# Weight statistics and quantisation of a ternary feed-forward layer, moved from the projections into attention

### What is the reference?

```
xn = layernorm(x)
q, k, v = xn @ wq.T + bq, xn @ wk.T + bk, xn @ wv.T + bv    # 32 heads of 64, RoPE on q and k
s  = causal_softmax(q k^T / 8) v, joined, @ wo.T + bo
quantize(w) = clip(round(w / (mean(|w|) + 1e-8)), -1, 1)
h  = sigmoid(xn @ quantize(w1).T) * (xn @ quantize(w2).T)    # w1, w2: 5632 x 2048
g  = silu(h @ quantize(w3).T)                                # w3: 2048 x 5632
out = x + s * g
```

### Which lines change?

- Gamma jobs are no longer emitted in the layernorm and projection stages, nor are quantisation jobs: both are emitted in attention alone. The gamma loads go from ScalarE's DMA queue to GpSimd's.
- emit_tail first emits gamma jobs one at a time; as soon as a matrix's threshold is known, each gamma job is followed by one quantisation job. Repacking and w3 jobs come after these, as before.
- 12 jobs instead of 8 follow every 12 score tiles, and 4 instead of 3 each tile of the output projection.
- Each matrix has a threshold step of its own (emit_p2_m), which sums over the partitions by a store to HBM and a load into one partition, and spreads the result by another store and load, instead of by two matmuls.

```diff
-            tl = P.dma("sq", gch[b][:, 0:cw], src, waits=[t_gred[b]])
+            tl = P.dma("sw", gch[b][:, 0:cw], src, waits=[t_gred[b]])
...
+            for m_ in range(3):
+                if gj_i == gbnd[m_]:
+                    t_gam_m[m_] = t_gam_last
...
-        emit_gamma_some(14)
...
+    def emit_p2_m(mi):
...
+        t_csl = P.emit("dve", (lambda a0, a1, m: lambda e: e.tensor_reduce(
+            gacc[:, NGJ + m:NGJ + m + 1], gacc[:, a0:a1], AX.X, ALU.add))(
+                c0, c1, mi), waits=[t_gam_m[mi]])
+        t_st1 = P.dma("sw", hbm_p2.ap()[mi:mi + 1, 0:128],
+                      gacc[:, NGJ + mi:NGJ + mi + 1], waits=[t_csl])
+        t_ld1 = P.dma("sw", p2sc[0:1, 0:128], hbm_p2.ap()[mi:mi + 1, 0:128],
+                      waits=[t_st1, p2_state["rd"]])
+        t_rd = P.emit("dve", (lambda m: lambda e: e.tensor_reduce(
+            p2sc[0:1, 256 + m:257 + m], p2sc[0:1, 0:128], AX.X, ALU.add))(mi),
+            waits=[t_ld1])
...
+        t_st2 = P.dma("sw", hbm_p2.ap()[3 + mi:4 + mi, 0:128],
+                      p2sc[0:1, 128:256], waits=[t_bc])
+        p2_state["bc"] = t_st2
+        t_ld2 = P.dma("sw", thv[:, mi:mi + 1], hbm_p2.ap()[3 + mi:4 + mi, 0:128],
+                      waits=[t_st2])
+        t_nv = P.emit("dve", (lambda m: lambda e: e.tensor_scalar_mul(
+            nthv[:, m:m + 1], thv[:, m:m + 1], -1.0))(mi), waits=[t_ld2])
...
-            gi = "qkv".index(mat) * OC + oc
-            if gi < 2:
-                emit_gamma_some(30)
-            elif gi == 2:
-                emit_gamma_some(10 ** 9)
-                emit_p2()
-                p2_done[0] = True
-            else:
-                emit_quant_some(10)
+            pass
...
     def emit_tail(k):
         left = k
         while left > 0:
+            for mi in range(3):
+                if not p2m_done[mi] and gj_i >= gbnd[mi]:
+                    emit_p2_m(mi)
+                    p2m_done[mi] = True
             if gj_i < len(gamma_jobs):
-                emit_gamma_some(min(left, len(gamma_jobs) - gj_i))
-                left = 0
...
+                emit_gamma_some(1)
+                left -= 1
+                if (left > 0 and qj_i < len(quant_jobs)
+                        and p2m_done[quant_jobs[qj_i][0]]):
+                    emit_quant_some(1)
+                    left -= 1
+                continue
...
         if job_tick % 12 == 0:
-            emit_tail(8)
+            emit_tail(12)
...
-            emit_tail(3)
+            emit_tail(4)
```

More of the change, by code:

```diff
@@ L164, in build_nc @@
     xnT_sc = nc.dram_tensor("xnT_sc", [D, L], BF16, kind=KI)
+    hbm_p2 = nc.dram_tensor("hbm_p2", [6, 128], F32, kind="Internal")
     q_sc = nc.dram_tensor("q_sc", [L, D], BF16, kind=KI)
@@ L253, in build_nc @@
     t_gam_last = None
+    t_gam_m = [None, None, None]
     def emit_gamma_some(k):
@@ L337, in emit_ln @@
         t_ln_last[:] = [t_xc, t_sq]
-        emit_gamma_some(14)
-    es2p = contextlib.ExitStack()
+    p2sc = nc.alloc_sbuf_tensor_at("p2sc", [1, 384], F32,
+                                   offset=B_OFF + B_SZ - 2 * GW * 4 - 2048)
+    ones1 = nc.alloc_sbuf_tensor_at("ones1", [1, 128], F32,
+                                    offset=B_OFF + B_SZ - 2 * GW * 4 - 512)
     t_thv = []
[L343 to L372, removed]
@@ new lines, in build_nc @@
+    p2_state = {"ones": None, "rd": None, "bc": None}
+    def emit_p2_m(mi):
+        rows, width = ((H, D), (H, D), (D, H))[mi]
+        c0 = 0 if mi == 0 else gbnd[mi - 1]
+        c1 = gbnd[mi]
+        if p2_state["ones"] is None:
+            p2_state["ones"] = P.emit("dve", lambda e: e.memset(ones1[0:1, :], 1.0))
+        t_csl = P.emit("dve", (lambda a0, a1, m: lambda e: e.tensor_reduce(
[8 more added lines that the diff above has]
+            waits=[t_ld1])
+        p2_state["rd"] = t_rd
+        t_th = P.emit("dve", (lambda m, ne: lambda e: e.tensor_scalar(
+            th_t[0:1, m:m + 1], p2sc[0:1, 256 + m:257 + m], 0.5 / ne, 0.5e-8,
+            ALU.mult, ALU.add))(mi, rows * width), waits=[t_rd])
+        t_bc = P.emit("dve", (lambda m: lambda e: e.tensor_scalar(
+            p2sc[0:1, 128:256], ones1[0:1, :], th_t[0:1, m:m + 1], 0.0,
+            ALU.mult, ALU.add))(mi),
+            waits=[t_th, p2_state["ones"], p2_state["bc"]])
+        t_st2 = P.dma("sw", hbm_p2.ap()[3 + mi:4 + mi, 0:128],
[5 more added lines that the diff above has]
+            nthv[:, m:m + 1], thv[:, m:m + 1], -1.0))(mi), waits=[t_ld2])
+        t_thv.append((t_ld2, t_nv))
@@ L442, in emit_quant_some @@
             qj_i += 1
-    p2_done = [False]
     t_wXT_free = [None, None]
@@ L725, in emit_repack_some @@
             rp_i += 1
+    p2m_done = [False, False, False]
     def emit_tail(k):
@@ L729, in emit_tail @@
         while left > 0:
+            for mi in range(3):
+                if not p2m_done[mi] and gj_i >= gbnd[mi]:
+                    emit_p2_m(mi)
+                    p2m_done[mi] = True
             if gj_i < len(gamma_jobs):
-                emit_gamma_some(min(left, len(gamma_jobs) - gj_i))
-                left = 0
[L733 to L736, removed]
+                emit_gamma_some(1)
[5 more added lines that the diff above has]
+                continue
+            if qj_i < len(quant_jobs):
+                if not p2m_done[quant_jobs[qj_i][0]]:
+                    return
                 n0 = qj_i
@@ L739, in emit_tail @@
                 left -= qj_i - n0
-            elif rp_i < len(repack_jobs):
+                continue
+            if rp_i < len(repack_jobs):
                 n0 = rp_i
@@ L743, in emit_tail @@
                 left -= rp_i - n0
-            elif w3_i < len(w3jobs):
+                continue
+            if w3_i < len(w3jobs):
+                if not p2m_done[2]:
+                    return
                 n0 = w3_i
@@ L747, in emit_tail @@
                 left -= w3_i - n0
-            else:
-                return
+                continue
+            return
     t_qt = [None, None, None]
@@ L945, in build_nc @@
     t_p5_dve = P.tok("dve")
-    while qj_i < len(quant_jobs) or rp_i < len(repack_jobs):
+    while (gj_i < len(gamma_jobs) or not all(p2m_done)
+           or qj_i < len(quant_jobs) or rp_i < len(repack_jobs)):
         emit_tail(8)
```

### Where does the old version spend its time?

One profiled execution on the slowest core, in us unless ns is written; L12 is line 12 of the kernel. 1 busy time (PEld: TensorE's weight loads), 2 busy tenths in 40 slices (PEclk: granted clock), 3 DMA queues, 4 the chain that ended last, 5 costly groups with the idle time before them and its releaser, 6 DMA issues.

```text
span 8062.8 us, 51104 instructions; the slowest of 8 cores (7985.7 to 8062.8 us)
## 1 busy us (share of the span) xinstructions
PE 4276.8 (53%) x15760; PEld 1494.5 (19%) x15760; DVE 2543.2 (32%) x3595; ACT 1349.6 (17%) x1656; POOL 893.9 (11%) x1440
## 2 busy tenths in 40 slices
PE   0011114555464333460222266666989977799966
PEld 0000001222121000010000011111434433344422
DVE  0154445555323444440333344443111111111111
ACT  0000001222101333330222233332000000000000
POOL 0000003444100111111000011000000001100011
PEclk9855557777786555555555555555999988899988
DMA  9755564343423333588222265001233222322232
GB/s 111 141 162 179 170 170 116 83 100 85 105 65 82 98 94 102 132 195 197 93 85 88 79 140 118 11 0 24 56 105 80 77 81 88 103 74 74 78 109 79
DMA packets 738445, 811.38 MB, mean 101 GB/s; under 512 B 507904, under 2 KB 577920, under 8 KB 735104
## 3 DMA queue, kind: packets, MB, share of 16 engines
q0 software_dynamic: 93376, 360.79, 17.2%
q1 hardware_dynamic: 596416, 300.49, 15.9%
q10 hardware_dynamic: 48384, 146.82, 6.1%
HBM read 533.23 MB, written 222.30 MB: 94 GB/s over the span
## 4 chain that ended last, share of the span: by engine, by line
PE 41%; DMA 25%; DVE 18%; issue 6%; SPq 4%; ACT 3%; another core or an unknown queue 1%; POOL 1%; DVEq 0%; ACTq 0%; POOLq 0%
PE p L1091 8%; PE p L1022 8%; PE p L1034 7%; DMA gch<-w 7%; PE psc L846 6%; PE psS L806 5%; DVE rcs L852 5%; SPq L97 4%; DMA w3ch<-w 4%; PE pqkv L486 3%; DMA w1q<-q2c 3%; PE ps L922 3%; DVE q2c L434 2%; DMA w2q<-q2c 2%; DVE gacc L263 2%
## 5 line engine op out<-in xcount | busy, mean ns | idle before, releaser
L846 PE MATMUL psc<-expb,VBUF 128*65 128x512 bf16 x1280 | 675.4, 630 | 738.1 <-ACT expb L814 452.7
L814 ACT ACTIVATE expb<-psS,negm 128x1024 bf16<-128x1024 f32 x640 | 709.1, 1113 | 1143.9 <-PE psS L806 1143.9
L486 PE MATMUL pqkv<-wXT,XNT 128*128 128x512 bf16 x3072 | 760.0, 404 | 113.5 <-ACT qe L498 97.1
L1091 PE MATMUL p<-w3b,HIDT 128*128 128x512 bf16 x2816 | 627.2, 387 | 238.7 <-DMA w3b<-w3qT 238.7
L1022 PE MATMUL p<-XNT,w12b 128*128 128x512 bf16 x2816 | 641.0, 381 | 63.9 <-issue 37.3
L806 PE MATMUL psS<-qtb,ktb 64*128 64x512 bf16 x1280 | 659.1, 617 | 17.0 <-DMA ktb<-k_sc 17.0
L1034 PE MATMUL p<-XNT,w12b 128*128 128x512 bf16 x2816 | 636.5, 379 | 1.8 <-DMA w12b<-w2qT 1.8
L854 PE MATMUL psbc<-rcs,ones 1*64 1x512 bf16 x128 | 76.8, 600 | 948.0 <-DVE rcs L852 948.0
L321 PE MATMUL pstr<-id_sb,xcb 128*128 128x128 bf16 x256 | 29.8, 309 | 1002.8 <-DVE xcb L308 1002.8
L852 DVE RECIPROCAL rcs<-psc 1x512 bf16<-1x512 f32 x128 | 429.5, 3355 | 264.6 <-PE psc L846 263.5
L263 DVE TENSOR_REDUCE gacc<-gch 128x1 f32<-128x1024 f32 (+1 forms) x272 | 321.6, 1187 | 457.0 <-DMA gch<-w 456.7
(11 more groups left out here) (107 smaller groups left out, 3086.7 us busy)
## 6 DMA issues: line engine op xcount, KB each, us to landing
gch<-w ACTq DMA_DIRECT2D x256, 512.0 KB, 4.5
dch<-w POOLq DMA_DIRECT2D x176, 512.0 KB, 4.5
w3ch<-w POOLq DMA_DIRECT2D x64, 704.0 KB, 5.1
w3b<-w3qT SPq DMA_DIRECT2D x16, 2816.0 KB, 19.1
w1q<-q2c POOLq DMA_DIRECT2D x88, 256.0 KB, 2.4
w2q<-q2c POOLq DMA_DIRECT2D x88, 256.0 KB, 2.3
w1qT<-rpb POOLq DMA_DIRECT2D x32, 704.0 KB, 6.1
w2qT<-rpb POOLq DMA_DIRECT2D x32, 704.0 KB, 6.6
```

The lines of the kernel that those rows point to most:

```text
L486: P.emit("pe", (lambda pp, dtt, ltt, wbb: lambda e: e.matmul(pp[:, :], XNT[:, dtt * L + ltt * 128:dtt * L + ltt * 128 + 128], wXT[wbb][:, ...
L814: t_exp = P.emit("act", (lambda ps_, ex_, gl, nn: lambda e: e.activation(ex_[:, 0:gl * 512], ps_[:, 0:gl * 512], AF.Exp, bias=negm[:, nn:n ...
L846: t_cm = P.emit("pe", (lambda vs, ex_, jj, st, sp: lambda e: e.matmul(psc[:, :], vs, ex_[:, jj * 512:(jj + 1) * 512], start=st, stop=sp))( ...
L1091: lambda e: e.matmul(pp[:, l4 * 512:(l4 + 1) * 512], HIDT[:, ht_ * 1024 + ltl_ * 128: ht_ * 1024 + ltl_ * 128 + 128], w3b[hh][:, hl * 512: ...
```

### What were the times without the change?

| What | Value |
|---|---|
| Time, median of 2 runs | 8181.15 us (8042.62 and 8319.67) |
| Profiled execution, its own time | 8064.35 us |
| Span of its slowest core (core 6) | 8062.8 us |
| Busy TensorE / VectorE / ScalarE / GpSimd | 53% / 32% / 17% / 11% of the span |
| Side jobs' share of the chain that ended last: gamma loads, w3 loads, stores of quantised w1 | 7%, 4%, 3% |
| Gamma load of 512 KB, issue to landing, median of 256 | 4.5 us |
| DMA busy until 300 us (casts of the projection weights) | 99 to 100% |

### What did the forecast say?

The prediction took in-order VectorE waiting for DMA as the bound: 8,064 - 1,030 removed before attention + 1,280 added in attention + 235 for thresholds and longer runs = 8,550 us, range 8,300 to 8,780; slower by over 2% 0.83.

### What happened to the run time?

Change in run time: +4.4%.

| | before | after |
|---|---|---|
| Median of the timed runs | 8090.65 us (8042.62 to 8374.6, 10 runs) | 8563.56 us (8411.23 to 8914.72, 11 runs) |
| Ratio | | 1.0441, 95% interval [1.0406, 1.0477] |
| Span of the profiled execution's slowest core | 8062.8 us (core 6) | 8524.9 us (core 7) |

The change makes the kernel slower by 4.4%. The ratio leaves out executions in which one die of the chip ran at a lower clock than the other, so it is smaller than the ratio of the two medians, and the profiled execution after, 8526.41 us at a mean granted clock of 0.68, is itself about 115 us longer than the quickest one (8411.23 us at 0.69).

A forecast was written before the change was run, and what follows sets the result against it.

The forecast's parts named there:

- Removed before attention: Layernorm and projections: side jobs leave in-order VectorE; 495 us layernorm gammas, 135 further gammas, about 400 quantisation jobs, together about 1,030 us.
- The gammas as a whole: Gamma jobs leaving the stages before attention: 495 us in the layernorm stretch and 135 us for 48 further gammas.
- the jobs were priced at 400: Between the projections: removing the 90 quantisation jobs there saves about 400 us.
- 88 gamma jobs alone in attention: Attention: 88 gammas, 12 a call with two loads ahead, cost about 31 us a call, 230 us in all.
- The pairs: Attention: gamma and quantisation jobs alternate, whole load latency in the chain; 8.9 us a pair, 48 a call, 30 calls, 1,430 us.
- The 86 quantisation jobs that stood in attention before: Attention before the change: these jobs cost about 4.4 us net each, 380 us, set against the added cost.
- Thresholds through HBM: Three thresholds that pass through HBM add an estimated 35 us.
- Longer runs of the other jobs: Longer runs of the repacking and w3 jobs, some now beside the output projection, add an estimated 200 us.
- The way it gave for the time to end on the other side: Attention: gamma load hides behind the job's store, a pair costs at most 5.07 us, attention gains about 720, time near 7,990.
- had bandwidth been the limit: Rival in the follow-ups: shared DMA or HBM bandwidth slows the loads; issuing them earlier changes nothing, about 8,500 us; no chance given.
- GpSimd's queue slow: Rival in the follow-ups: loads from GpSimd's queue are slow in themselves; earlier issue gains under 100 us; no chance given.

### Why was the prediction right?

The main cause: moving the side jobs shortened the stages up to attention by 1131 us and lengthened attention by 1417 us. In attention a gamma job (load 512 KB of a weight, sum its absolute values on VectorE) and a quantisation job followed each other by turns. Each gamma load was issued only after the store of the quantisation job before it, and VectorE, which takes its instructions in order, stood still for the whole load: a pair of jobs took 9.5 us, 6.3 of them waiting for that load. With the same loads issued one job earlier, and nothing else altered, a pair took 5.1 us, that stretch of attention was 553 us shorter, and the kernel took 7970.13 us, which is 0.9825 of the kernel before (interval [0.9686, 0.9964]) instead of 1.0441. Attention was then still 821 us longer than before (3842 us), but that is less than the stages ahead of it had gained. What made the change a loss is therefore neither the moved work itself nor memory bandwidth, but the order of issue.

Point by point, what was forecast and what the traces show. A call is the group of 12 side jobs behind every 12 score tiles. Time lost to side jobs in a stretch of attention is the stretch less 3.0 us for each score tile done in it, since 200 score tiles passed undisturbed in the 600 us from 5000 to 5600 us before, 36 us for 12; these losses are estimates.

- **Removed before attention: forecast 1,030 us, measured 1131.** The layernorm tiles return every 21.3 us instead of 53.1 (first to last centred tile, 337.9 to 1134.1 us before, 340.0 to 659.2 after), 509 us over 16 tiles where 495 were forecast. The gammas as a whole gave 606 us (630 forecast): that much later attention starts when they alone are put back. The rest, 525 us, belongs to the 90 quantisation jobs and the old threshold step; the jobs were priced at 400, and this is the term that was too small.
- **88 gamma jobs alone in attention: forecast 230 us, measured about 225.** They take the stretch from 1450.4 to the first quantisation at 1981.3, in which 96 score tiles pass. That leaves 243 us, 18 of them for the first threshold.
- **The pairs: forecast 8.9 us each (the terms given for it add up to 8.75), 48 us a call and 1,430 us in all; measured about 1,325.** One took 9.5 us in the stretch shown, so the mechanism was right; the sum was too high. The stretch of 2396 us passes 351 score tiles, which leaves 1,343 us, 17 of them for the second threshold. The 30 calls occupied VectorE for 1,469 us (51 us in the call from 2468.75 to 2519.94), no less than forecast, but the score tiles between two calls took only 32 us on average (33 from 2435.91 to 2468.75) instead of 36: part of a call's tiles had passed TensorE and ScalarE while VectorE waited. The step that failed is the assumption that no attention work passes beside a call.
- **The 86 quantisation jobs that stood in attention before: credited 380, measured about 365** (2581.7 to 3349.6 us, less 134 score tiles).
- **Thresholds through HBM: forecast 35 us, measured 56** (VectorE waits 41.0 and 15.0 us, three each).
- **Longer runs of the other jobs: forecast 200 us, measured about 310.** From the last quantisation to the first w3 job, mostly repacking, it takes 561 us beside 69 score tiles in place of 476 beside 94: 160 us more, of which 21 are the third threshold. The w3 jobs give about 40. The output projection grew by 128 us. It waits 48.9 us for its first weights and 49.5 for its second, where it waited 22.6 us in all before, since the transposes of w3, the last of which started at 4984.8 us before, now go on in SyncE's queue until 6038.5. The rest, an estimated 59 us, comes from its 1024 matmuls, 437 ns each at the median instead of 379, at a granted clock of 0.73 instead of 0.95. The order on SyncE's queue:

```profile
5829.88 82.83 SPq L97 DMA_TRANSPOSE rpb<-w3q  x24
5912.80 21.20 SPq L97 DMA_TRANSPOSE woT<-wo_bf  x16
5934.11 24.57 SPq L97 DMA_TRANSPOSE rpb<-w3q  x8
```

  Attention ended at 5888.7 us, and the projection's weights were transposed only behind the 24 transposes of w3, from 5912.80 on.

The forecast of 8,550 us thus rests on a chain that the runs confirm, with terms that erred in both directions: the pairs about 105 us too dear, the other jobs 110 too cheap, the thresholds 20 too cheap, the gain 100 too small, and 48 us of the feed-forward layer not foreseen. That the sum came within 25 us of the profiled execution (8526.41 us) is luck; the mechanism and the side on which it falls are not. The way it gave for the time to end on the other side, a gamma load hidden behind the store at near 7,990 us, is what the kernel with the earlier load does at 7970.13.

Rivals: had bandwidth been the limit, issuing the loads earlier would have changed nothing; it saved 553 us of the pairs' stretch. Nor is GpSimd's queue slow for these loads: from issue to landing they took a median of 4.7 us on it, and 4.5 before on ScalarE's. Moving only the loads to ScalarE's queue saved 310 us of that stretch, since there they no longer stand behind the store, but the store then landed in 4.5 us instead of 2.4 and became the wait. With the gammas back at the layernorm tiles and the quantisation jobs left in attention, the kernel took 1.0113 of the time before (interval [1.0045, 1.0181]), so that part of the move was at most a small loss: attention started 525 us earlier and lasted 607 us longer than before. Not tried: the change with 8 jobs a call instead of 12, so what the longer calls add is not known.

The feed-forward layer's 48 us go with the granted clock and not with its work. In the profiled execution after, two cores had 0.93 in this stage and took 2160 and 2167 us, as the cores before did (0.92 to 0.93, 2157 to 2188 us); the other six, the slowest core among them, had 0.87 to 0.89 and took 2236 to 2295 us. Why their clock was lower stays open.

The Trainium skill, on the page "DMA: Bandwidth & Descriptors", section "Rules for kernel authors", advises to issue a DMA early, compute, and wait on its semaphore late. The trace agrees: issued one job earlier, the same load cost VectorE 259.3 us of waiting in attention instead of 1068.2. The same page of the Trainium skill, in "Issuing engines are not separate DMA queues", says that DMAs of all issuing engines run on the same 16 engines and interleave, and that issuing from several engines saves only issue time. The landing of the store, 2.4 us when issued ahead of GpSimd's own loads and 4.5 just behind a load of ScalarE's queue, fits the interleaving, though no run isolates it. But the choice of the issuing engine was worth 310 us of the pairs' stretch here, because it decides behind which wait a load is issued.

### What carries over to other kernels?

Before moving background jobs into another stage, write down the chain of one job on the in-order engine that the stage needs, and who issues its DMAs behind what: a load that follows a store in the same issuing stream starts only when the store's data are ready, even though, as here, a second buffer stands free. Count the chain per call, not the busy time: here 3.2 us of work per pair cost 9.5. And look at the queue that the next stage's first loads share with the moved jobs, because what no longer fits into the stage is paid there.

### What was not expected of the hardware?

- Two 512 KB loads and a 256 KB store in flight together: the store landed in 2.4 us when it was issued ahead of the loads on their own queue, and in 4.5 us when one of the loads came from ScalarE's queue just before it.
- A sum over 128 partitions through HBM, a store and a load of 512 bytes in turn, held VectorE for 12.6 us the first time and up to 16.2, and the way back for 5.0, with next to nothing else in flight: the DMA engines' busy share was 0.00 from 1957 to 1971 us and 0.01 from 4428 to 4445. The store of one 4-byte value from each of the 128 partitions took a median of 6.9 us from issue to landing, longer than a gamma load of 512 KB (4.7).
- In the output projection after, a matmul of 512 columns took 437 ns at the median on the two cores whose granted clock in that stage was 0.73. On the six others, at 0.83 to 0.84, it took 379 ns, no more than on all cores before at 0.95 to 0.96.
